# A decoder layer on one core: input statistics of the attention, made two batches ahead and stored earlier

## The diff under test

The statistics of a batch are made two steps ahead instead of one: VectorE's `ln_stats(0, b + 2)` stands at the head of step b, GpSimd's `rstd(0, b + 2)` lies between the two halves of `low_ahead`, and the store of the statistics goes out at that point, behind the store of the first low half. `stat_d` has a row for each batch. The batch's own turn only loads: its input and its statistics, one behind the other. `mean_var0` has still one buffer, so the first `bn_aggr` of a batch waits on VectorE until the store of the batch before has landed. In VectorE's step, tile 0 of `z_lo` now stands before `kv_mask`, tile 1 behind it. The last loop step of GpSimd and of VectorE is written out.

```diff
--- before.py
+++ after.py
@@ -74,7 +74,7 @@
         kpad_d = nc.dram_tensor("kpad_d", (CH, KPAD + 1), F32).ap()
         kpad_hl_d = nc.dram_tensor("kpad_hl_d", (2, CH, KPAD + 1), F32).ap()
         prod_hl_d = nc.dram_tensor("prod_hl_d", (2, len(HALVES), P, DC * B * NPAIR), F32).ap()
-        stat_d = nc.dram_tensor("stat_d", (S, 2), F32).ap()
+        stat_d = nc.dram_tensor("stat_d", (B, TPB, P, 2), F32).ap()
         xs_d = nc.dram_tensor("xs_d", (B * S + SLOT, D + NE), F32).ap()
 
         PS = ctx.enter_context(nc.psum_tensor("PS", [P, 8, 512], F32))
@@ -305,6 +305,8 @@
                         ahead_context(n + AHEAD + j, j)
                 sp.wait_ge(ahead, made + AHEAD_LOW[0])
                 store_half(1, n, ahead_prod[0], lo_out)
+                if not last:
+                    store_stats(b + 1)
                 sp.wait_ge(ahead_hi, n + 2)
                 store_half(0, n + 1, ahead_high, hi_out)
                 sp.wait_ge(ahead, made + AHEAD_LOW[1])
@@ -314,14 +316,18 @@
                     for k in range(2):
                         load_toeplitz(sp, WHOLE[k], k)
 
+            def store_stats(b):
+                sp.wait_ge(rss[0], b + TPB)
+                sp.dma_start(stat_d[bass.ds(b, 1)].rearrange("o t p j -> p (o t) j"), mv[0][:]).then_inc(stat_out, 16)
+
             def turned_batch(b):
                 sp.wait_ge(xT_lo, TPB * b)
                 sp.dma_start(xz[:], xT[bass.ds(b, 1)].rearrange("o p c s -> p (o c) s")).then_inc(xt_mr_in, 16)
-                sp.wait_ge(rss[0], b + TPB)
-                sp.dma_start(stat_d.rearrange("(t p) j -> p t j", p=P), mv[0][:]).then_inc(stat_out, 16)
                 sp.wait_ge(stat_out, 16 * (b - (DIRECT - 1)))
-                sp.dma_start(mr, bass.AP(tensor=stat_d.tensor, offset=0, ap=[[0, P], [2 * P, TPB], [1, 2 * P]])).then_inc(xt_mr_in, 16)
-
+                sp.dma_start(mr, stat_d[bass.ds(b, 1)].rearrange("o t p j -> o t (p j)").broadcast_to([P, TPB, 2 * P])
+                             ).then_inc(xt_mr_in, 16)
+
+            store_stats(DIRECT)
             with sp.Fori(DIRECT, B - 1) as b:
                 turned_batch(b)
                 ahead_batch(b)
@@ -393,8 +399,7 @@
 
             wait_apart(pool, kpad_out, 16 * KPADS)
             wait_apart(pool, w_lo, W_PARTS)
-            with pool.Fori(DIRECT - 1, B - 1) as b:
-                rstd(pool, 0, b + 1, mv[0][:, :, 1])
+            def ahead_and_norm(b, last=False):
                 s = b - (DIRECT - 1)
                 products_ahead(0, s)
                 products_ahead(1, s)
@@ -410,7 +415,14 @@
                                             ALU.mult).then_inc(z_done, 1)
                 low_ahead(0, s)
                 rstd(pool, 1, b - 1)
+                if not last:
+                    rstd(pool, 0, b + 2, mv[0][:, :, 1])
                 low_ahead(1, s)
+
+            rstd(pool, 0, DIRECT, mv[0][:, :, 1])
+            with pool.Fori(DIRECT - 1, B - 2) as b:
+                ahead_and_norm(b)
+            ahead_and_norm(B - 2, last=True)
             wait_apart(pool, lo_out, 16 * len(HALVES))
             products(pool, 0)
             pool.wait_ge(qp_done, B)
@@ -541,6 +553,8 @@
                         wait_apart(dve, x1_done, TPB * b + t + 1)
                     dve.bn_stats(stt[ln][:, t], X[:, TPB * b + t]).then_inc(bn[ln], 1)
                     wait_apart(dve, bn[ln], TPB * b + t + 1)
+                    if ln == 0 and t == 0 and not (isinstance(b, int) and b <= DIRECT):
+                        wait_apart(dve, stat_out, b * 16 - 16 * DIRECT)
                     dve.bn_aggr(mv[ln][:, t], stt[ln][:, t]).then_inc(mvs[ln], 1)
 
             def ln_norm_first(t):
@@ -561,8 +575,8 @@
                     dve.tensor_tensor(xTl[:, :, t * P:(t + 1) * P], PS[:, 6 + t].rearrange("p (c n) -> p c n", c=DC),
                                       xTh[:, :, t * P:(t + 1) * P].bitcast(F32), ALU.subtract).then_inc(xT_lo, 1)
 
-            def z_lo(b):
-                for t in range(TPB):
+            def z_lo(b, tiles):
+                for t in tiles:
                     dve.wait_ge(xT_hi, TPB * b + t + 1)
                     dve.tensor_tensor(xTl[:, :, t * P:(t + 1) * P], xz[:, :, t * P:(t + 1) * P],
                                       xTh[:, :, t * P:(t + 1) * P].bitcast(F32), ALU.subtract).then_inc(xT_lo, 1)
@@ -643,8 +657,10 @@
                     k_phi(b)
                     qp(b)
                 else:
-                    if not last:
+                    if isinstance(b, int) and b < DIRECT:
                         ln_stats(0, b + 1)
+                    elif not (isinstance(b, int) and b > B - 3):
+                        ln_stats(0, b + 2)
                     if not (isinstance(b, int) and b < 2):
                         ln_norm(1, b - 2)
                     qp(b)
@@ -661,9 +677,11 @@
                     ln_norm(0, b + 1)
                 if not first:
                     x_add(b - 1, tiles=range(TPB) if last else (0,))
+                if not first and not last:
+                    z_lo(b + 1, tiles=(0,))
                 kv_mask(b)
                 if not first and not last:
-                    z_lo(b + 1)
+                    z_lo(b + 1, tiles=(1,))
                     x_add(b - 1, tiles=(1,))
                 if isinstance(b, int) and b < DIRECT - 1:
                     x_lo(b + 1)
@@ -673,6 +691,8 @@
                 if not first:
                     ln_stats(1, b - 1)
                 att_norm(b)
+                if isinstance(b, int) and b == DIRECT - 1:
+                    ln_stats(0, b + 2)
                 if last:
                     ln_norm(1, b - 1)
 
@@ -714,8 +734,9 @@
             dve.wait_ge(memsets, 3)
             step(0, first=True)
             step(1)
-            with dve.Fori(2, B - 1) as b:
+            with dve.Fori(2, B - 2) as b:
                 step(b)
+            step(B - 2)
             step(B - 1, last=True)
             a_lo(B - 1, bank=4)
             for t in range(TPB):
```

## What the kernel has to compute

```python
def _layernorm(x, axis=-1, eps=1e-05):
    m = jnp.mean(x, axis=axis, keepdims=True)
    v = jnp.var(x, axis=axis, keepdims=True)
    return (x - m) / jnp.sqrt(v + eps)

# attention, x is (8, 256, 512), 16 heads of 32
    q = _heads(hidden_states @ q_w.T + q_b, b, s)
    k = _heads(hidden_states @ k_w.T + k_b, b, s)
    v = _heads(hidden_states @ v_w.T + v_b, b, s)
    qp = jax.nn.elu(q) + 1.0
    kp = jax.nn.elu(k) + 1.0
    kv = jnp.einsum('bhsd,bhse->bhde', kp, v)
    z = jnp.einsum('bhsd,bhd->bhs', qp, kp.sum(axis=2))[..., None]
    attn = jnp.einsum('bhsd,bhde->bhse', qp, kv) / (z + EPS)
    out = attn.transpose(0, 2, 1, 3).reshape(b, s, HID)
    return out @ o_w.T + o_b
...
    x = x + _L0_attn_ref(_layernorm(x, axis=-1), ...)
    x = x + _L0_xattn_ref(ctx_2048, ctx_2048, _layernorm(x, axis=-1), ssm_kernel, D, 8)   # long convolution of products
    x = x + _L0_ffn_ref(_layernorm(x, axis=-1), ...)                                      # 16 routed experts and a shared one
    return x
```

## Baseline

| what | value |
|---|---|
| runs | 857.2 us median (855.78 to 857.35) |
| span of the profiled execution | 856.0 us |
| TensorE busy | 832.1 us (97%) |
| VectorE, ScalarE, GpSimd busy | 551.0, 390.2, 505.5 us |
| share of the chain that ended last: TensorE, DMA, VectorE, GpSimd | 68%, 9%, 8%, 5% |
| of the whole chain: store `stat_d<-mean_var`, load `Tz<-stat_d` | 4%, 3% |

### Its profile

One profiled execution on the slowest core, in us unless ns is written; L12 is line 12 of the kernel. 1 busy time (PEld: TensorE's weight loads), 2 busy tenths in 40 slices (PEclk: granted clock), 3 DMA queues, 4 the chain that ended last, 5 costly groups with the idle time before them and its releaser, 6 DMA issues.

```text
span 856.0 us, 14689 instructions
## 1 busy us (share of the span) xinstructions
PE 832.1 (97%) x4466; PEld 706.5 (83%) x4466; DVE 551.0 (64%) x849; ACT 390.2 (46%) x620; POOL 505.5 (59%) x516
## 2 busy tenths in 40 slices
PE   8999999999999999999999999999999999999995
PEld 7888898888877888888887788888888888888884
DVE  6776767685657788998769775544555544555431
ACT  5333433343133533443652255555655555655552
POOL 2187777786248678864621434666656666656654
PEclk9999999999999999999999999999999999999998
DMA  8634343434118897760210496888999889999866
GB/s 285 215 102 138 107 143 118 148 108 151 47 37 293 282 307 243 238 202 8 98 52 8 139 340 154 212 219 190 190 199 221 200 217 189 193 201 220 208 115 85
DMA packets 69993, 145.90 MB, mean 170 GB/s; under 512 B 11712, under 2 KB 23488, under 8 KB 69824
## 3 DMA queue, kind: packets, MB, share of 16 engines
q1 hardware_dynamic: 52928, 104.90, 37.9%
q0 software_dynamic: 17024, 40.48, 26.1%
HBM read 100.37 MB, written 44.99 MB: 170 GB/s over the span
## 4 chain that ended last, share of the span: by engine, by line
PE 68%; DMA 9%; DVE 8%; issue 6%; POOL 5%; ACT 1%; SPq 1%; POOLq 0%; DVEq 0%; ACTq 0%
PE PS L226 17%; PE PS L228 17%; PE PS L227 16%; PE PS L239 9%; DMA stat_d<-mean_var 4%; PE PS L1796 4%; DMA Tz<-stat_d 3%; POOL prod L392 2%; DVE QY L1189 2%; DMA prod_hl_d<-prod 2%; POOL QY L392 1%; POOL xn L409 1%; PE PS L744 1%; DVE term L1179 1%; PE PS L749 1%
## 5 line engine op out<-in xcount | busy, mean ns | idle before, releaser
L226 PE MATMUL PS<-QY_rounded,wh 128*128 128x512 f32 (+1 forms) x376 | 153.2, 408 | 0.0
L228 PE MATMUL PS<-QY_rounded,wl 128*128 128x512 f32 (+1 forms) x376 | 145.7, 388 | 0.0
L1511 POOL DMA_INDIRECT out_y<-QY,idy x72 | 114.4, 1589 | 44.7 <-ACT QY L1605 33.8
L227 PE MATMUL PS<-QY_rounded,wh 128*128 128x512 f32 (+1 forms) x312 | 120.1, 385 | 0.0
L2067 DVE TENSOR_TENSOR hTl<-hh,hTh 128x512 fp32r<-128x512 f32 (+1 forms) x39 | 27.5, 704 | 107.5 <-ACT hTh L1586 107.5
L1488 POOL DMA_INDIRECT xg<-xs_d,idx x64 | 77.1, 1204 | 28.8 <-issue 14.2
L228 PEld LDWEIGHTS PS<-QY_rounded,wl 128*128 128x128 f32 x376 | 70.6, 188 | 15.1
L226 PEld LDWEIGHTS PS<-QY_rounded,wh 128*128 128x128 f32 x376 | 71.1, 189 | 11.0
L1082 POOL TENSOR_TENSOR term<-Y,Q 128x768 f32<-128x768 f32 x32 | 59.7, 1866 | 31.6 <-PE PS L239 10.6
L1605 ACT ACTIVATE QY<-PS,WPOS 128x512 f32<-128x512 f32 x76 | 52.3, 688 | 55.3 <-PE PS L228 55.3
L2049 DVE TENSOR_TENSOR wl<-ws,wh 128x1024 fp32r<-128x1024 f32 x57 | 69.9, 1225 | 9.5 <-ACT wh L1594 9.4
(11 more groups left out here) (256 smaller groups left out, 2120.3 us busy)
## 6 DMA issues: line engine op xcount, KB each, us to landing
ws<-in_gu_w SPq DMA_DIRECT2D x38, 512.0 KB, 5.5
prod_hl_d<-QY SPq DMA_DIRECT2D x18, 576.0 KB, 3.6
ws<-in_dn_w SPq DMA_DIRECT2D x20, 512.0 KB, 6.8
C<-in_ctx SPq DMA_DIRECT2D x32, 256.0 KB, 5.4
odd_high<-prod_hl_d SPq DMA_DIRECT2D x12, 576.0 KB, 5.7
odd_low<-prod_hl_d SPq DMA_DIRECT2D x12, 576.0 KB, 5.8
Tz<-kpad_d SPq DMA_DIRECT2D x20, 256.0 KB, 5.3
xs_d<-xn SPq DMA_DIRECT2D x16, 256.0 KB, 2.0
```

The lines of the kernel that those rows point to most:

```text
L226: pe.matmul(out_, lh, rh, start=first, stop=False)
L227: pe.matmul(out_, lh, rl, start=False, stop=False)
L228: return pe.matmul(out_, ll, rh, start=False, stop=last)
L1511: nc.gpsimd.indirect_dma_start(out=out, out_offset=bass.IndirectOffsetOnAxis(ap=idy[:, t:t + 1], axis=0), in_=yo[:, t], in_offset=None, co ...
```

## Measured

New time over old: 1.010, so slower.

The kernel takes 863.9 us (median of six executions) where the kernel before takes 856.4 us: ratio 1.010, 95% interval 1.008 to 1.012. It is slower, by about 7.5 us, where 5.2 us less were forecast. (One of the six, at 938.2 us with a mean granted clock of 0.848, is left out of the ratio; the other five lie from 862.9 to 866.9 us around 863.1.) The profiled execution took 863.1 us, its span is 861.1 us.

A forecast was written before the change was run, and what follows sets the result against it. The prediction held that the attention loop through VectorE, DMA and GpSimd, not TensorE's work, set the pitch. Four steps of 27.67 us from 87.07 save 5.2 us: 857.2 - 5.2 = 852.0, taken as 852.2 us, between 849.8 and 856.0.

The forecast's parts named there:

- What bounds the steps before: Attention, 87 to 203 us: the loop through VectorE, DMA and GpSimd, not TensorE's work, sets the 28.47 us pitch.
- TensorE's own pitch: Attention, one batch per loop step: with the store out of the chain, TensorE's work alone would set 27.67 us.
- nothing is added to TensorE: Whole kernel: the change gives TensorE no further work, and everything behind 203 us moves along unchanged.
- 5.9 us from the chain: Chain to the next batch's input: the statistics' store goes out a batch earlier, freeing up to 5.9 us.
- The way to the slower side that the forecast named: Head of each step: VectorE waits for the store, some 2 us reach TensorE in five steps; about 862 us, slower 0.08.
- the hoped-for 5.2 us: Attention: four steps of 27.67 us from 87.07 end at 197.75 instead of 202.92 us, 5.2 us sooner.
- the four steps that the forecast gave a new pitch: Attention from 89.06 to 202.92 us: 113.86 us in four steps, each to fall from 28.47 to 27.67 us.
- The 2.0 us that it hoped to win ahead of them: Before the four steps: without the first wait, 1.99 us, TensorE would begin at 87.07 instead of 89.06 us.
- the wait before 89 us: TensorE's first wait for VectorE's residual addition, 1.99 us, ahead of the transposes at 89.06 us; expected to vanish.

## Review

### Why the prediction was wrong

**What bounds the steps before: right.** The forecast read that TensorE waited for VectorE's residual addition, this stood behind the low parts of the next input, and these behind the store and load of the statistics. With the store out of the chain those waits (0.46 to 1.99 us before four sets of transposes) are gone.

**TensorE's own pitch: right in size, and not reached.** The forecast put it at 27.67 us a step. With GpSimd's norm of the next batch held back by one wait, and also with VectorE's bias addition moved to the head of its step, the steps ran at 27.47 us. In the changed kernel they run at 29.14 us.

**The step that failed: that TensorE's own pitch would take over, and that "nothing is added to TensorE".** The forecast took 5.9 us from the chain and let all other durations stand. But that chain ends in four GpSimd operations over 128x512 elements (the norm of the next batch), and these came forward to where VectorE makes the key minimum and adds the bias to the residual, for two tiles each. VectorE's operations read SBUF as GpSimd's do, and beside the norm the pair of key minima takes 2.10 us (in three of four steps) and the pair of bias additions 3.50 us, where they took 1.17 to 1.35 and 1.28 to 2.18 us before. They stand in VectorE's queue ahead of the low parts of the attention, so these come late, and TensorE waits 1.2 us for them in nearly every step, before the output projection. The rest of the 1.67 us over 27.47 lies in the stretch behind that wait, where the key-value product waits for VectorE's next results (0.62 us at 201.93 us, where the trace names the wait).

**The main cause of the 7.5 us is this overlap.** With one wait more, which lets GpSimd begin the norm only when VectorE has made the low parts of the attention, the kernel took 855.9 us instead of 863.9, a ratio of 0.9998 to the kernel before (0.9979 to 1.0016); the pair of bias additions took 1.28 us, and the attention's last transposes started 8.0 us sooner. With the bias addition alone moved to the head of VectorE's step it took 857.4 us, and the steps had the same 27.47 us.

**The way to the slower side that the forecast named was the wrong one, and that its 862 us came near was luck.** It was that VectorE would wait for the store at the head of each step, and that 2 us of this would reach TensorE in five steps. VectorE does wait there, 2.9 to 4.3 us. With the store reading a small buffer of its own, and this wait so removed, the kernel took 864.4 us, no less: VectorE then waited for ScalarE's exponential and for the key product, which come at the same point of the step as before. In the steps behind 90 us the wait lies wholly in that slack. It counts only in the step at 70 to 90 us, about 2 us in the traces, and only once the overlap is removed.

**Where the hoped-for 5.2 us are.** With both repairs, the store's small buffer and the norm held back, the trace shows the attention from the transposes of the second batch at about 30 us to those of the last at 244.0 us as 214.4 us; in the kernel before it is 218.4 us. That is 3.9 us of the forecast, and all of it lies in the four steps that the forecast gave a new pitch (109.9 us instead of 113.9). The 2.0 us that it hoped to win ahead of them, by taking away the wait before 89 us, did not come: the way there from the first transposes took 59.1 us with both repairs and 59.0 before, as TensorE waited 1.13 us for the low parts of the attention there instead. The timed kernel took 854.6 us, a ratio of 0.9987 (0.9967 to 1.0008), which resolves none of this. One reason is the trace that the forecast was worked out from: its span of 856.0 us is 2.5 us above the median span of 25 other executions of the kernel before (853.5, from 851.0 to 857.2), so it may hold waits that most executions don't; only this one was traced. Behind the last transposes the traces of six kernels (before, changed, and four variants of the changed one) span 607.3 to 609.9 us with the same work, a spread not much below the gain; what makes it wasn't tried.

**Which operations were stretched.** Between 95 and 200 us one bias addition, two inputs in SBUF, took 1792 ns on average in the changed kernel and 679 ns where the norm came later; `aTl` (the low parts of the attention), which has one input in PSUM, took 676 and 686 ns. The Trainium skill, page "SBUF — State Buffer", section "Who interferes with whom", says that a VectorE instruction with two inputs in SBUF contends with a GpSimd instruction that reads SBUF, that one with at most one SBUF input outside the two-port modes does not, and that the loser waits for the whole instruction. The trace agrees in kind for these two. The key minimum has one SBUF input and was stretched as well, from 538 to 963 ns on average; that would fit only if it ran in a two-port mode, which no run here shows. The table below shows the two kernels by line, first the changed one, then the one with the later norm (count | busy us, mean ns | idle before).

```profile
L643 DVE TENSOR_TENSOR X<-X,ob 128x512 f32 x6 | 10.5, 1791 | 0.0
...
L638 DVE TENSOR_TENSOR aTl<-PS,aTh 128x512 fp32r<-128x512 f32 x8 | 5.1, 676 | 0.0
```

```profile
L639 DVE TENSOR_TENSOR aTl<-PS,aTh 128x512 fp32r<-128x512 f32 x8 | 5.2, 686 | 0.3 <-ACT aTh L479 0.3
...
L644 DVE TENSOR_TENSOR X<-X,ob 128x512 f32 x6 | 3.8, 679 | 0.0
```

### What to carry to other kernels

When a wait is taken away, ask not only what the freed work releases, but at which moment it will now run and beside what: here GpSimd's wait of 5.66 us for the load had kept the norm out of VectorE's path. Before GpSimd work is pulled forward, look for VectorE operations on the critical path with two SBUF inputs in the new window, and either hold the GpSimd work back by one wait or put those operations elsewhere. A wait that a change adds is judged by what the engine waits for next: 3 us of it cost nothing in the later steps here, since the key product came no earlier. And a forecast from one trace is no surer than that execution is typical: this one was 2.5 us above the median.

### What the runs showed of the hardware that was not expected

- A VectorE addition over 128x512 in SBUF grew from 0.68 to 1.79 us on average beside a run of GpSimd operations of the same shape, by 1.1 us, close to the 1.29 us that one such GpSimd operation takes by itself. GpSimd's operations grew as well, from 1.29 to between 1.50 and 1.76 us on average: neither engine kept its pace.
- `scalar_tensor_tensor` (`kp`, two inputs in SBUF) grew likewise, from 0.68 to 1.24 us on average beside the norm.
- The store of the statistics, 2 KB, landed 2.9 to 4.4 us after its issue in the changed kernel and 5.6 to 6.8 us in the kernel before (five stores each behind 60 us). Before, it was issued 0.45 us behind the load of the batch's input, and now ahead of it; that this makes the difference wasn't tried.
